# A Mamba-2 block and two feed-forwards on one core: decay products on ScalarE, x added in the down sweeps, and feed-forward steps moved

**Trace summary.** How to read it: one execution, slowest core, us unless ns; L and a number is a source line. 1 busy time by engine, 2 the same in 40 slices (tenths; PEclk the granted TensorE clock), 3 DMA queues, 4 the chain that set the end, 5 groups by cost and what they waited for, 6 DMA issues and landing times.

```text
span 1166.2 us, 15422 instructions
## 1 busy us (share of the span) xinstructions
PE 1061.7 (91%) x5074; PEld 865.2 (74%) x5074; DVE 767.8 (66%) x1401; ACT 467.6 (40%) x785; POOL 671.4 (58%) x633
## 2 busy tenths in 40 slices
PE   4898898988739999989999999999999999999996
PEld 4776777777527788777878887778788778788784
DVE  6889988899764564588366555754755684765554
ACT  4555565655332333443223334523333532334320
POOL 6454655567744688562568884516886535887300
PEclk9899999989869999999999999999999999999998
DMA  4202121112210343652424446451255524244533
GB/s 181 92 28 62 39 72 63 55 58 79 71 56 37 126 144 109 217 175 99 170 80 144 145 152 203 151 183 61 100 181 196 174 92 161 86 148 157 199 105 109
DMA packets 68038, 138.83 MB, mean 119 GB/s; under 512 B 7680, under 2 KB 14080, under 8 KB 67840
## 3 DMA queue, kind: packets, MB, share of 16 engines
q1 hardware_dynamic: 67968, 137.95, 35.1%
HBM read 94.93 MB, written 42.99 MB: 118 GB/s over the span
## 4 chain that ended last, share of the span: by engine, by line
PE 59%; DVE 19%; issue 9%; POOL 6%; ACT 5%; DMA 2%; SPq 0%; DVEq 0%; ACTq 0%; POOLq 0%
PE bank L741 33%; PE bank L799 6%; PE bank L801 6%; PE bank L800 6%; DVE acc L1243 5%; POOL slot_lo L1607 3%; PE bank L599 2%; PE bank L601 2%; PE bank L600 1%; ACT slot_hi L966 1%; DVE a_lo L1374 1%; DVE y_lo_b L1280 1%; DVE xf L1343 1%; POOL hf_lo L1626 1%; DVE hf_lo L1367 1%
## 5 line engine op out<-in xcount | busy, mean ns | idle before, releaser
L1607 POOL TENSOR_TENSOR slot_lo<-slot_raw,slot_hi 128x448 fp32r<-128x448 f32 x200 | 228.3, 1174 | 127.6 <-ACT slot_hi L966 127.6
L741 PE MATMUL bank<-hf_hi,slot_hi 128*128 128x512 f32 x700 | 276.3, 395 | 18.7 <-DVE hf_lo L1367 9.7
L741 PE MATMUL bank<-hf_hi,slot_lo 128*128 128x512 f32 x700 | 274.8, 393 | 0.0
L741 PE MATMUL bank<-hf_lo,slot_hi 128*128 128x512 f32 x700 | 274.7, 392 | 0.0
L741 PEld LDWEIGHTS bank<-hf_hi,slot_hi 128*128 128x128 f32 x700 | 132.9, 190 | 50.6 <-issue 10.1
L799 PE MATMUL bank<-dn_hi,a_hi 128*128 128x512 f32 x400 | 161.0, 403 | 7.8 <-DVE a_lo L1374 4.5
L1374 DVE TENSOR_TENSOR a_lo<-araw,a_hi 128x512 fp32r<-128x512 f32 x100 | 99.8, 1008 | 89.8 <-ACT a_hi L1018 89.5
L801 PE MATMUL bank<-dn_hi,a_lo 128*128 128x512 f32 x400 | 158.8, 397 | 0.0
L800 PE MATMUL bank<-dn_lo,a_hi 128*128 128x512 f32 x400 | 158.8, 397 | 0.0
L741 PEld LDWEIGHTS bank<-hf_lo,slot_hi 128*128 128x128 f32 x700 | 133.1, 190 | 27.6
L741 PEld LDWEIGHTS bank<-hf_hi,slot_lo 128*128 128x128 f32 x700 | 132.8, 190 | 28.0
(11 more groups left out here) (160 smaller groups left out, 1839.3 us busy)
## 6 DMA issues: line engine op xcount, KB each, us to landing
act_scratch<-prod SPq DMA_DIRECT2D x50, 512.0 KB, 2.9
araw<-act_scratch SPq DMA_DIRECT2D x100, 256.0 KB, 2.9
slot_raw<-in_w_gu SPq DMA_DIRECT2D x50, 384.0 KB, 4.1
dn_raw<-in_w_dn SPq DMA_DIRECT2D x50, 256.0 KB, 4.5
a<-in_w_gu SPq DMA_DIRECT2D x50, 128.0 KB, 3.6
xin<-in_x SPq DMA_DIRECT2D x16, 256.0 KB, 3.1
xres<-in_x SPq DMA_DIRECT2D x16, 256.0 KB, 2.6
h_scratch<-h1b SPq DMA_DIRECT2D x16, 256.0 KB, 3.0
```

What stands on the lines that cost most here:

```text
L741: mm = nc.tensor.matmul(psum[:], w[slot][:, wb, k, :], h[:, xb, k, :], start=start and k == 0 and i == 0, stop=k == 1 and i == 2, skip_gro ...
L1607: G.tensor_tensor(lo[:, part], w[:, part], hi[:, part].bitcast(F32), ALU.subtract).then_inc(wt_lo, 1)
```

**Timings so far.**

- time of the kernel (median of 3): 1167.94 us
- profiled execution: its time / its span: 1168.0 / 1166.2 us
- TensorE matmul busy: 1061.7 us (91%)
- VectorE busy: 767.8 us (66%)
- GpSimd busy: 671.4 us (58%)
- ScalarE busy: 467.6 us (40%)
- chain that ended last: TensorE 59%, VectorE 19%, issue 9%, GpSimd 6%, ScalarE 5%
- mean granted TensorE clock: 0.967

**Computes.**

```python
# x: 2048 tokens x 512, float32; layernorm has no weights
def mamba2(x):            # 4 heads of 128, state 128, chunks of 128 tokens
    z, xs, Bs, Cs, dt = split(x @ w_in.T)
    xs, Bs, Cs = silu(causal_conv4(concat(xs, Bs, Cs)) + conv_b)
    dt = softplus(dt + dt_bias)
    cs = cumsum(dt * -exp(A_log))                  # in a chunk
    att = (C @ B.T) * where(tri, exp(cs_q - cs_k), 0)
    y = att @ (xs * dt) + (C @ state) * exp(cs) + D * xs
    return (y * silu(z)) @ w_out.T                 # state carried over chunks
h1 = x + mamba2(rmsnorm(x) * ln1_w)
h2 = rmsnorm(h1) * ln2_w
x2 = layernorm(x + h1 + (silu(h2 @ gate_w.T) * (h2 @ up_w.T)) @ down_w.T)     # 1792 wide
out = layernorm(x2 + (silu(x2 @ W_gate.T) * (x2 @ W_up.T)) @ W_down.T)    # 1376 wide
```

**Patch.**

1. `decay_inputs`: the products at_hi and at_lo (tri times das, 4 heads) go from GpSimd (one operation of 128x512 each) to ScalarE (four of 128x128 each). GpSimd keeps mdt.
2. x + h1 is no longer made and stored in the mixer: the down sweeps load h1 and x and GpSimd adds them near the end of each sweep.
3. The two sweeps of a phase accumulate in different bank sets, and the next phase's units begin in the set of the first sweep.
4. The layer norm's small steps are spread singly over a unit (three places in a unit in place of two) or four to a down step.
5. ScalarE's high parts of weights come after the second Silu of a unit, or in the last down step; GpSimd's low parts of weights and down rows come one unit later. Loads of pairs, stores of y and loads of the residual are at other steps.
6. The ring of weights and the a_hi/a_lo buffers start at multiples of 512 bytes.

```diff
-        first.append(last[-1])
+        first.append(1 - last[-1])
+def sweep_banks(ph, s):
+    return 1 - LAST_SET[ph] if s == 0 else LAST_SET[ph]
-    return (2, 5, 8, 11) if FS[ph] == F_MLP else (1, 3, 5, 7)
+    return (2, 5, 8, 10) if FS[ph] == F_MLP else (1, 3, 5, 7)
-    ring_at = place[0] = (place[0] + 63) // 64 * 64
+    ring_at = place[0] = (place[0] + 511) // 512 * 512
+    xr = [sb(f"xr{i}", [DM]) for i in range(CPF)]
+    place[0] = (place[0] + 511) // 512 * 512
     a_hi = [sb(f"a_hi{i}", [HALF], F32R) for i in range(STEP_BUFS)]
+    a_lo = [sb(f"a_lo{i}", [HALF], F32R) for i in range(STEP_BUFS)]
...
 # sync: transfers
-                sp.wait_ge(xh_ready, i.of(CPT, c + 1))
-                sp.dma_start(rows(xh_dram, i, T1, c), xres[c][:]).then_inc(xh_out[c], 16)
-                dram = xh_dram if normed(ph) else x2_dram
-                sp.dma_start(res[c][:], dram[r:r + P, :]).then_inc(res_in[c], 16)
+                sp.dma_start(res[c][:], source(ph)[r:r + P, :]).then_inc(res_in[c], 16)
+                if normed(ph):
+                    sp.dma_start(xr[c][:], x[r:r + P, :]).then_inc(xr_in[c], 16)
...
 # tensor: unit and down_step
+                if u == 0 and ph:
+                    pe.wait_ge(res_ready, CPF * (2 * ph - 1))
-                    elif f == 0:
-                        pe.wait_ge(res_ready, CPF * 2 * ph + c + 1)
-                    psum = bank[UNIT_BANKS[1 - LAST_SET[ph]][c]]
+                    elif f == 0 and ph < NPH - 1:
+                        pe.wait_ge(hf0_lo, PAIRS * (ph + 2))
+                        pe.wait_ge(hfx_lo, PAIRS * (ph + 2))
+                    elif f == 0:
+                        pe.wait_ge((silu0_done, u2_ready, prod0_ready, prod1_ready)[c], UNITS)
+                    psum = bank[UNIT_BANKS[sweep_banks(ph, s)][c]]
...
 # scalar
+            def decay_inputs(i, c, b):
+                act.wait_ge(dt_step, i.of(DT_STEPS, DT_STEPS))
+                reached(act, e_full, i.of(CPT, c))
+                for at, das in ((at_hi, das_hi), (at_lo, das_lo)):
+                    for h in range(H):
+                        col = c * H + h
+                        op = nc.scalar.activation(at[:, h, :], tri[:], ACT.Copy,
+                                                  scale=das[b][:, col:col + 1].bitcast(F32))
+                    op.then_inc(at_ready, 1)
...
 # scalar: mixer_slot, after the projection, the squares and high_of_weights
+                    if c < CPT - 1:
+                        decay_inputs(i, c + 1, parity(i))
+                    else:
+                        decay_inputs(i.next(), 0, 1 - parity(i))
                     load_exp_table(i.of(CPT, c + 1))
...
 # scalar: unit and down_step
-                if u and u + 2 < F:
-                    high_of_weights(g + 2)
-                if u == 0 and ph:
-                    for v in range(2):
-                        if last_down(ph - 1, v) + 5 >= FS[ph - 1]:
-                            high_of_weights(g + v)
...
-                if u == 0 and ph:
+                if u + 2 < F and (u or ph):
                     high_of_weights(g + 2)
...
-                    if s == 1 and f == last_down(ph, v) + 5:
+                    if s == 1 and f == min(last_down(ph, v) + 5, F - 1):
                         high_of_weights(U0[ph] + F + v)
...
 # vector: the layer norm's steps in a unit
-                            norm.part(2 * f + k)
+                            if k == 0 and f < 2:
+                                norm.stats(2 * f)
+                                norm.stats(2 * f + 1)
+                            elif k == 0 and f < F - 3:
+                                norm.small()
+                                norm.small()
+                            elif k == 0 and f < F - 1:
+                                norm.apply(2 * (f - F + 3))
+                                norm.apply(2 * (f - F + 3) + 1)
+                            elif k == 1 and f >= 2:
+                                norm.small()
...
 # gpsimd: unit and down_step
-                if u + 2 < F:
-                    low_of_weights(g + 2)
+                if 0 < u < F - 1 and (u > 1 or ph):
+                    low_of_weights(g + 1)
-                if u >= F - 3:
-                    for f in range(F):
-                        if units_before(ph, f) == u - (F - 4):
-                            low_of_down(ph, f)
+                if u >= F - 2:
+                    lows_of_down(ph, u - (F - 3))
+                if s == 0 and f == 0:
+                    lows_of_down(ph, 3)
+                if normed(ph) and f == (F - 2 if s == 0 else F - 3):
+                    for c in range(CPF):
+                        double_residual(2 * ph + s, c)
...
 # gpsimd: decay_inputs and mixer_slot
-                reached(pool, e_full, i.of(CPT, c))
-                for at, das in ((at_hi, das_hi), (at_lo, das_lo)):
-                    G.tensor_tensor(at[:], over_heads(tri[:]), over_queries(das[b][:, c * H:(c + 1) * H].bitcast(F32)),
-                                    ALU.mult).then_inc(at_ready, 1)
-                if not first:
-                    double_residual(i.next(-1), c)
```

More of the change, by code:

```diff
@@ L75 @@
 LN_STEPS = CPF + 8 + 3 * NEWTON
+LN_SMALL = LN_STEPS - CPF
 PAR_CONVW = 0
@@ L320, in build @@
         h1_out = [sem(f"h1_out{c}") for c in range(CPT)]
-        xh_out = [sem(f"xh_out{c}") for c in range(CPT)]
+        xr_in = [sem(f"xr_in{c}") for c in range(CPF)]
         xf_in = [sem(f"xf_in{c}") for c in range(4)]
@@ L552, in _ @@
                         load_downs(ph, f - (F - 4))
-                    if ph and f == 4:
+                    store_act(g)
+                    if ph and f == F - 2:
                         for c in range(CPF):
                             store_y(ph - 1, 1, c)
[L556 to L560, removed]
+                    if f == F - 2 and ph < NPH - 1:
                         load_pair(ph + 1, 0)
@@ L571, in _ @@
                             load_downs(ph, 4)
+                        if s == 0 and f == 4:
+                            for c in range(CPF):
+                                load_res(ph, 0, c)
                         if n + RAW_BUFS < 2 * F:
@@ L575, in _ @@
                             for j in range(2):
-                                if f == pair_steps(ph)[j]:
+                                if f == pair_steps(ph)[j] + 2:
                                     load_pair(ph + 1, j + 2)
-                        if s == 1 and f == 5:
+                        if s == 1 and f == 9:
                             for c in range(CPF):
@@ L1105, in _ @@
             projection(Tile(0), 1)
+            act.wait_ge(consts_ready, 5)
+            decay_inputs(Tile(0), 0, 0)
             for c in range(CPT):
@@ L1381, in add_results @@
                     dve.wait_ge(acc_full, CPF * n + c + 1)
-                    dve.wait_ge(res_in[c], 16 * (n + 1))
-                    V.tensor_tensor(res[c][:], bank[UNIT_BANKS[1 - LAST_SET[ph]][c]][:], res[c][:],
+                    if normed(ph):
+                        dve.wait_ge(res_doubled, CPF * n + c + 1)
+                    else:
+                        dve.wait_ge(res_in[c], 16 * (n + 1))
+                    V.tensor_tensor(res[c][:], bank[UNIT_BANKS[sweep_banks(ph, s)][c]][:], res[c][:],
                                     ALU.add).then_inc(res_ready, 1)
@@ L1391, in __init__, with stats @@
                     self.root = None
+                    self.k = 0
                 def base(self, k):
                     return LN_STEPS * self.n + k
[L1396 to L1401, removed]
+                def stats(self, c):
+                    dve.wait_ge(res_ready, CPF * self.n + c + 1)
+                    V.bn_stats(f_stats[:, c, :], res[c][:]).then_inc(ln_step, 1)
@@ L1402, in moments, with small @@
+                def small(self):
+                    k = self.k
+                    if k >= LN_SMALL:
+                        return
+                    self.k += 1
                     n, base = CPF, self.base
                     even, odd = f_stats[:, :, 1], f_stats[:, :, 4]
-                    dve.wait_ge(ln_step, base(n))
-                    V.tensor_tensor(f_mean[:], even, odd, ALU.add).then_inc(ln_step, 1)
-                    V.tensor_tensor(f_dif[:], even, odd, ALU.subtract).then_inc(ln_step, 1)
@@ L1407, in moments @@
[L1407 to L1418, removed]
@@ L1420, in newton @@
-                def newton(self, steps):
-                    for _ in range(steps):
+                    if k == 0:
+                        dve.wait_ge(ln_step, base(n))
+                        V.tensor_tensor(f_mean[:], even, odd, ALU.add).then_inc(ln_step, 1)
+                    elif k == 1:
+                        V.tensor_tensor(f_dif[:], even, odd, ALU.subtract).then_inc(ln_step, 1)
+                    elif k == 2:
+                        V.tensor_tensor(f_m2[:], f_stats[:, :, 2], f_stats[:, :, 5], ALU.add).then_inc(ln_step, 1)
+                    elif k == 3:
```

(84 more changed lines are left out.)

10 lines of the change are left out of this document (4 added, 6 removed).

**Predicted.** The prediction took a steady mixer tile (36.50 us) as limited by TensorE (busy 32.70 us) and VectorE (32.57 us), VectorE stretched by GpSimd. It summed 1167.9 - 10 - 7 - 2.5 to about 1148 us, between 1131 and 1163 us.

**Outcome.** The edit saved 3.1% of the run time.

The changed kernel took 1130.78 us (median of four runs, 1130.08 to 1132.19) against 1166.76 us for the kernel before on the same chip: a ratio of 0.9689, 95% interval 0.9669 to 0.9709, so 36 us less. The forecast was 1148 us, between 1131 and 1163 us.

The account below looks back on a forecast made before the run.

Parts of the forecast that it names:

- the stall in the units: Feed-forward, second unit of a phase: TensorE idle 2.3 of 21 us behind late-split weights; moving the split saves 7 us over three phases.
- the places of the operands: Operand buffers starting at multiples of 512 bytes: nothing was expected from them.
- the mixer's term: Mixer: of about 5 us of VectorE time a tile keeps only about 1.5 us; over seven tiles 10 us.
- GpSimd stretches VectorE's taps: Mixer: six taps take 5.05 us beside GpSimd; taking three of four GpSimd operations out brings them to about 2.5 us.
- ScalarE's price: Mixer: eight small products ahead of the exponential's table load cost about 0.2 us each, 1.6 us a chunk.
- The sweeps' banks: Down sweeps: with alternating banks the second no longer waits for the first's result additions; about 0.6 us in four phases, 2.5 us.
- the four GpSimd additions per sweep finish before its last step: Down sweeps: GpSimd's four additions were claimed done before each sweep's last step; no separate time was given.
- The way to the slower side: Mixer: ScalarE's products at 0.3 us, fully on the path in 16 chunks, cost 38 us against 20 gained; near 1186 us; slower 0.10.

**Why the prediction was wrong.**

The direction was right and the size was not: 19 us were forecast, 36 us came. The steps that failed are the price of the stall in the units, 7 us against 13.3 us measured, and the places of the operands, put at nothing against 5 us measured. Two smaller ones add to them: the mixer's term was 3 us short, and no term covered the last units of the phases, 3.9 us.

The main cause of the gain is that work of GpSimd and ScalarE, which held up what TensorE waited for, was moved. GpSimd's doubling of the residual (x + h1) was taken out of the mixer: alone this shortened the mixer by 15.3 us, from 351.7 to 336.4 us, and lost more than that in the feed-forward, so that the kernel took 1171.74 us. ScalarE's splitting of weights was moved behind the Silu that VectorE waits for: alone this brought only 6 us (1160.49 us), since it took 4.3, 4.3 and 3.1 us off three phases and phase 0 lost 6.5 us. Together, with the stores and loads of the second sweep at a later step, they took the kernel to 1146.62 us, 22 of the 36 us. ScalarE's order needs the doubling gone: the 17.5 us of phase 0's fourth unit fell to 9.5 us with it. That x in the sweeps needs the later step in the queue is read from the traces and was not run apart.

**The mixer, 10 us forecast, 13.1 us measured.** The mechanism, that GpSimd stretches VectorE's taps and that removing its work frees them, was right: six taps fell from 5.05 to 2.46 us against 2.5 us forecast, and the tile from 36.5 to 33.8 us against 35 us. The 2.7 us hold for its steady tiles alone: measured from one residual addition to the next, the seven tiles gained 14.9 us together, 0.1 to 4.4 us each, and the first addition came 1.7 us later. The sum credited this to the decay products together with the doubling, without telling them apart. They differ. With the doubling alone gone the tile took 34.4 us, since that work costs no other engine of the mixer anything. With the decay products alone moved the tile took 35.8 us, since TensorE then waited up to 4.6 us at a time for ScalarE. With the decay products put back on GpSimd in the changed kernel the time was 1131.30 us against 1130.78 us: the move the forecast reasoned about most made no difference.

**ScalarE's price, 0.2 us a product forecast.** Eight products took 2.44 us, 0.31 us each, not 1.6 us together; the price was half as much again as forecast. It did not turn the result, since VectorE's gain was larger. That it is why the products bring nothing is argued from TensorE's waits for them, 18.2 us in all in the changed kernel's mixer.

**The stall in the units, 7 us forecast, 13.3 us measured.** The term took the idle time of a window of 21 us, 2.3 us, three times. The stall was there and went, but it cost 4.2 to 4.5 us in each of three phases, whose third unit fell from about 14 to 9.5 us: 2.3 us of idle, and behind it 3.4 us at a granted clock of 0.50, which is 1.7 us more. The window of the forecast ended at 610 us, just before that stretch began at 610.6 us. The cause was also put wrongly in part. Late weights were named, but TensorE had its weights and waited 2.06 us for a sum of VectorE, and this was late because ScalarE had stood 7.02 us in its queue ahead of a Silu. The units as a whole gained 15.7 us. Phase 0 had 2.8 us in its fourth and fifth units (10.8 and 11.0 us against 9.5 us), which went with the doubling alone and so do not belong to ScalarE's order. The last units gave 3.9 us, since VectorE now makes the first low part of the activations before TensorE asks for it. Against this the change has a new wait, 1.9 us in the first unit of phase 1 and again in that of phase 2, where VectorE waits for GpSimd's additions.

**The sweeps' banks, 2.5 us forecast.** The forecast took 0.6 us in each of four phases. In the kernel before TensorE waited for the first sweep's result additions 0.64 us in phases 0 and 1, 1.95 us in phase 2 and not at all in phase 3, 3.2 us in all; so the sum was near, and its spread over the phases was not. With the places put back the sweeps were still 2.0 us shorter than before. What the alternation also protects from is the change's own late addition: in the kernels with x in the sweeps and without alternating banks the second sweeps of phases 0 and 1 grew by 1.7 to 2.7 us. That "the four GpSimd additions per sweep finish before its last step" was wrong for the second sweeps: in the changed kernel VectorE waited 9.1 us for the first of them.

**The places, nothing forecast.** This step failed outright: the term was put at nothing without a reason. Starts at multiples of 512 bytes shorten the distance between matmuls of a down sweep from 232 to 227 ns; 1200 x 5 ns is 6 us, and with nothing but the places put back to multiples of 64 bytes the changed kernel took 1135.74 us, 5 us more. The trace of the kernel before had the sign of it: 227 ns in the units, 232 ns in the sweeps, between starts, for products of the same shape.

**The way to the slower side**, ScalarE's products wholly on the path of all 16 chunks, came with its price (0.31 us each) and not with its effect: VectorE's 4 to 5 us a tile were larger.

Not tried: the layer norm's single steps alone, the earlier low parts of the last unit alone, the later step of stores and loads alone, and the changed kernel without its alternating banks. The kernel with the doubling moved, ScalarE's new order and the later step in the queue had 0.9 and 0.4 us left in the third and fifth units of phases 1 and 3, which are gone in the changed kernel; that the spread steps took them is argued, not shown.

**What to carry to other kernels.**

- When a stall is priced from a window, take the length of the whole unit against an undisturbed one (13.8 against 9.5 us here), not the idle time alone: here 1.7 us of lower clock stood behind 2.3 us of idle.
- Before work is moved from an engine that stretches its neighbour, ask who takes it. Work that leaves the stage altogether (the doubled residual, 2.1 us a tile) brings the stage all it frees, and has to be placed anew where it goes (it took up to 7.7 us in a unit there, 17.3 in place of 9.6 us); work that another engine of the same loop takes (the decay products, 0.7 us a tile alone, nothing in the end) gave most of it back.
- In engines and queues that work in order, an operation whose result is needed only later can hold what everyone waits for now (7.02 us ahead of a Silu, 6.4 us ahead of a load of weights). Place it behind that, and test such moves together as well as alone, since one alone can look like a loss (1171.74 us) and take 15 us off its stage.

**What the hardware showed.**

An operation of VectorE on SBUF can last as long as the GpSimd operation beside it, whatever its size. In the kernel before, two elements in each partition took 1.31 us beside a GpSimd operation; in the changed one the same operation had none beside it and took 0.16 us:

```profile
170.22 1.31 POOL L1705 TENSOR_TENSOR ldt<-ldt,mdt 128x512 f32<-128x512 f32 x1 [6.92 <-ACT ldt L922]
...
170.24 1.31 DVE L1170 TENSOR_SCALAR var<-sumsq 128x2 f32<-128x2 f32 x1
```
```profile
164.55 0.16 DVE L1191 TENSOR_SCALAR var<-sumsq 128x2 f32<-128x2 f32 x1
```

The taps say the same: 0.41 us each alone, and up to one GpSimd operation of 1.0 to 1.5 us for a tap. Not every operation is held: at 152.68 us in the changed kernel one of eight elements took 0.17 us although a GpSimd operation ran, and the next one took 1.27 us. Operations that read PSUM were untouched (0.68 to 0.70 us for 512 columns in both kernels), and so were the layer norm's statistics, which read 512 columns of SBUF (0.68 us). The Trainium skill, "GPSIMD Engine Reference", section "Specifications", says that GpSimd's SBUF interfaces are shared with VectorE and names the instructions that contend: those with two SBUF inputs and those in a two-port perf mode. For two inputs the trace agrees, six taps in 5.05 us against 2.46 us. The operation above has one SBUF input and was held too; whether it is of the second kind no run here shows.

A matmul of 512 columns started every 227 ns with the operands of the down sweeps at multiples of 512 bytes and every 232 ns without, in all four phases. Why the units' products kept 227 ns from either place is open.
